# A language-model block in float32 on one core: attention units re-cut by query tile instead of by head

## The chip, the cores and the metric

The kernel runs on one core of a Trainium2 chip. The metric is the device time of one execution in microseconds (us), lower is better; the time of a kernel is the median of its runs. PE is TensorE (PEld its weight loads), DVE is VectorE, ACT is ScalarE, POOL is GpSimd, SP is SyncE, whose queue issues nearly all the transfers.

## The reference

4096 token ids (16 rows of 256) pass through an embedding, one attention layer and one routed feed-forward layer. Cut to what matters:

```
h = (emb[x] @ W + b) * sqrt(512)                      # [16, 256, 512]
n = layernorm(h)
q = n @ Wq (16 heads of 32);  k, v = n @ Wk, n @ Wv (4 KV heads of 32, each serves 4 query heads)
scores = q k^T / sqrt(32), masked to keys j <= i;  w = softmax(scores)
h = h + (w v) @ Wo
m = layernorm(h)
vecs = A m  (64 arrows of 16);  arrows = norm(vecs);  the 4 longest arrows are chosen
h = h + m @ W^T + bias + (chosen vecs / 4 through B)
```

A sequence has 256 tokens, so the window of 256 and the slope term change nothing for allowed keys.

## The kernel before, in words

A block is one sequence: 256 tokens in two tiles t of 128 (`TT = 2`), and there are 16 blocks. Products are done with operands split into a high and a low part in the type fp32r, three matmuls for one exact product; so `vec_chunk`, `base_chunk`, `delta_chunk` and `out_chunk` are three matmuls of 512 columns each. For the scores the three parts are stacked on 96 partitions (`q_stack`, `k_stack`), by transfers that SP issues (`stack_first`: five, `stack_last`: one, for each of the four KV heads c). Transposes and the product with the values (`values`) are plain float32.

The kernel is a software pipeline written out by hand. `iteration(b)` exists once for each engine and fixes the order of that engine's instructions: attention of block b, feed-forward of block f = b - 1, and embedding, q, k and v of block n = b + 1 are interwoven. Every engine runs its list in order and waits on semaphores (`after`, `wait_ge`; `free` waits until an accumulator in PSUM has been read).

Attention has two passes over the scores.

1. `score(b, h)` on PE makes the scores of head h with queries on the partitions: two matmuls, one for each query tile, both 256 keys wide, into one half of `ps_s`. `minimum` on DVE adds the mask and takes the row minimum (128 keys for tile 0, 256 for tile 1), `exps` on ACT sums the exponentials. The head h + 2 may be scored when `exps` of h has run. After eight heads `log_sums` on ACT, `make_shift` on POOL, `shift_turn` on PE, `shift_hi` and `shift_lo`, and two transfers (`stack_shift`) put the logarithm of the sum of these eight heads as two more rows into `q_stack`; after all sixteen, the same again.
2. `score_by_key(b, c, j)` makes the shifted scores with keys on the partitions, three units for each c, 512 columns each, all into the one bank `ps_t`: j = 0 and j = 1 take key tile 0 and both query tiles of two heads, j = 2 takes key tile 1 and query tile 1 of all four heads. `mask_out` on DVE masks what is on the diagonal (256 columns for j < 2, 512 for j = 2), `prob_out` on ACT takes the exponential into `work`. A unit starts when `prob_out` of the unit before has run. `values(b, c)` multiplies with v: four head groups side by side in the array, 256 columns for key tile 0 and 128 for key tile 1; `o_hi`, `o_lo` split the result for `out_chunk`.

`residual` and `out_chunk` build h1 in `ps_vec`; `stats`, `rstd_ffn` (POOL), `norm_x`, `x_turn`, `x_hi`, `x_lo` make the normalized input of the feed-forward; `square`, `norms`, `choose`, `route_arrows`, `sum_arrows`, `spread` (POOL), `u_turn`, `ut_hi`, `ut_lo` and `finish` are its routing, and `gram_product`, `variance`, `rstd_attn` (POOL), `e_scale`, `e2_turn` normalize the next block.

The six weight matrices of 1 MB arrive through two staging buffers while the first blocks run: `load_piece(i)` on SP, `split(i)` on ACT (high part) and on POOL (low part). `load_piece(i)` for i >= 2 waits for the POOL half of `split(i - 2)`.

Of the kernel before, what the change touches and what calls it, by code (L numbers as in the profile page):

```python
# [13 lines left out]
P = 128  # L14
HEADS = 16
KV = 4
# [7 lines left out]
def tower_kernel(nc, ids, emb, w_tok, b_tok, w_q, w_k, w_v, w_o, a_t, b_t, w_t, bias, out):  # L24
# [24 lines left out]
    with ExitStack() as ctx:  # L49
# [48 lines left out]
        prob0 = work[:, 0:4 * D].rearrange("p (i g q) -> p i g q", i=2, g=GROUP)  # L98
        prob1 = work[:, 4 * D:6 * D].rearrange("p (i g q) -> p i g q", i=2, g=GROUP)
# [38 lines left out]
        row_min = sb("row_min", [P, KV, GROUP, TT])  # L138
        row_sum = sb("row_sum", [P, KV, GROUP, TT])
# [6 lines left out]
        ot_h = sb("ot_h", [P, KV, S], F32R)  # L146
        ot_l = sb("ot_l", [P, KV, S], F32R)

        we_low = ot_h[:, :, :].rearrange("p c s -> p (c s)")[:, 0:D]
        m_low = ot_l[:, :, :].rearrange("p c s -> p (c s)")[:, 0:QKV]  # L150
# [124 lines left out]
        heads = [(c, g) for c in range(KV) for g in range(GROUP)]  # L275
# [13 lines left out]
        def _(sp):  # L289
# [40 lines left out]
            stack_high(we_a, we_b, we_stacked)  # L330
            stack_low(we_a, we_b, we_low, we_stacked)

            def stack_first(b, c):

                after_apart(sp, tp_done, b - 1, 3 * KV, 3 * c + 3)
# [23 lines left out]
            def stack_shift(b, p):  # L359
                after_apart(sp, shiftl_ready, b, 2, p + 1)  # L360
                for row, part in ((STACK, shift_h), (STACK + 1, shift_l)):
                    dst = q_stack[row:row + 1, 2 * p:2 * p + 2, :, :, :].rearrange("o c g t q -> o (c g t) q")
# [6 lines left out]
            def iteration(b):  # L369
                f, n = b - 1, b + 1  # L370
                attn, ffn, more = live(b), live(f), live(n)
                fresh = more and not first(n)
                if more:
                    stack_first(n, 0)
                if ffn:
                    store(f, 0)
                if more:
                    stack_last(n, 0)
                    stack_first(n, 1)
                if isinstance(b, int) and b == 0:  # L380
                    load_piece(5)
                if isinstance(n, int) and n == 0:
                    load_piece(2)
                if more:
                    stack_last(n, 1)
                    stack_first(n, 2)
                    stack_last(n, 2)
                if isinstance(n, int) and n == 0:
                    load_piece(3)
                if more:  # L390
                    stack_first(n, 3)
                if ffn:
                    store(f, 1)
                if more:
                    stack_last(n, 3)
                    stack_shift(n, 0)
                if isinstance(n, int) and n == 0:
                    load_piece(4)
                if more:
                    stack_shift(n, 1)  # L400
# [13 lines left out]
        def _(pool):  # L414
# [45 lines left out]
            def make_shift(b, p):  # L460
# [3 lines left out]
                                        row_min[:, 2 * p:2 * p + 2, :, :].rearrange("p c g t -> p (c g t)"),  # L464
                                        ALU.subtract).then_inc(shift_part, 1)
                nc.gpsimd.tensor_tensor(missed[:, p, :], missed[:, p, :],
                                        row_sum[:, 2 * p:2 * p + 2, :, :].rearrange("p c g t -> p (c g t)"),
# [35 lines left out]
            def iteration(b):  # L503
                f, n = b - 1, b + 1
                attn, ffn, more = live(b), live(f), live(n)
                fresh = more and not first(n)
                if ffn:
# [5 lines left out]
                if fresh:  # L513
                    double(n)
# [4 lines left out]
                if ffn:  # L519
                    spread(f, 0)  # L520
                if fresh:
                    rstd_attn(n)
                if isinstance(b, int) and b == 0:
                    split(2)
                if ffn:
                    add_bias(f, 0)
                if isinstance(n, int) and n == 0:
                    split(1)
                if ffn:
                    add_bias(f, 1)  # L530
                if attn:
                    make_shift(b, 1)
                if ffn:
                    spread(f, 1)
                if isinstance(b, int) and b == 0:
                    split(3)
                if live(n + 1):
                    gather(n + 1)
                if fresh:
# [20 lines left out]
        def _(act):  # L560
# [15 lines left out]
            def e2_hi(b):  # L576
# [5 lines left out]
                nc.scalar.copy(e2_b[0:120, :], ps_o[:, :][0:120, S:2 * S]).then_inc(e2b_ready, 1)  # L582
                nc.scalar.copy(e2_a[:, :], ps_o[:, :][:, 0:S]).then_inc(e2h_ready, 1)

            def k_hi(b):
# [3 lines left out]
                nc.scalar.mul(k_h[:, :], ps_o[:, :][:, 0:S], -1.0).then_inc(kh_ready, 1)  # L589

            def q_hi(b, i):
                for c in range(KV):
# [3 lines left out]
                               (ps_vec[:, 0, :], ps_vec[:, 1, :])[i]).then_inc(qh_ready, 1)  # L596

            def v_out(b):
                after(act, pv_done, b - 1, KV, KV)
                act.wait_ge(v_done, b + 1)  # L600
                nc.scalar.copy(v_tok[:, :, :],
                               ps_turn[:, :][:, :].rearrange("p (t n) -> p t n", t=TT)[:, :, KD:2 * KD]).then_inc(v_ready, 1)

            def exps(b, h):
                c, g = heads[h]
                after_apart(act, min_ready, b, HEADS, h + 1)

# [950 lines left out]
```

## Time and profile before

| | us |
|---|---|
| median of 3 runs | 899.21 (897.65 to 901.82) |
| the profiled execution, its own time | 897.85 |
| its span, first to last instruction | 896.1 |
| PE busy in the span | 854.1 |
| DVE, ACT, POOL busy | 647.6, 536.0, 257.2 |

The span has three parts: about 89 us of setup and of the first block, then whole iterations of about 51.6 us, then the feed-forward of the last block. An engine that is idle while PE works costs nothing unless PE waits for it later.

### The profile page before, as it was taken

How to read it: one execution, taken by the hardware profiler on the slowest of the kernel's cores; microseconds unless marked ns; L12 is line 12 of the kernel's file. 1: busy time of each engine (PE TensorE's matmuls, PEld its weight loads, DVE VectorE, ACT ScalarE, POOL GpSimd, SP SyncE). 2: the span in 40 equal slices, each digit the busy share in tenths (PEclk: the TensorE clock that was granted, in tenths of full speed). 3: DMA queues.
4: the chain of work that ended last, by engine and by line, in shares of the span. 5: the costliest groups of instructions: out<-in, count | busy, mean ns of one | idle time of the engine just before them, and what ended most of it. 6: DMA issues, size and time to landing. Idle time of an engine off the chain costs nothing.

```text
span 896.1 us, 18895 instructions
## 1 busy us (share of the span) xinstructions
PE 854.1 (95%) x4964; PEld 673.3 (75%) x4964; DVE 647.6 (72%) x1965; ACT 536.0 (60%) x1724; POOL 257.2 (29%) x407
## 2 busy tenths in 40 slices
PE   4378999999999999999999999999999999999998
PEld 2255878788787878788787878878787887878666
DVE  3365868779686877869687777968677796868654
ACT  2577756566665656666665566656656666656421
POOL 2437322314132321413132141413223141323112
PEclk9658999999999999999999999999999999999999
DMA  6725040220404022030403113040311204040000
GB/s 205 191 62 138 2 98 20 58 59 7 109 1 98 18 64 52 20 95 1 98 18 79 37 39 76 1 107 9 86 30 48 67 5 111 1 98 19 14 12 23
DMA packets 31274, 51.05 MB, mean 57 GB/s; under 512 B 8696, under 2 KB 16888, under 8 KB 31252
## 3 DMA queue, kind: packets, MB, share of 16 engines
q1 hardware_dynamic: 30164, 49.48, 21.4%
q0 software_dynamic: 1088, 1.31, 0.9%
q8 instruction: 10, 0.16, 0.1%
q14 instruction: 12, 0.10, 0.0%
HBM read 9.60 MB, written 8.39 MB: 20 GB/s over the span
## 4 chain that ended last, share of the span: by engine, by line
PE 89%; DVE 3%; ACT 3%; DMA 2%; issue 1%; POOL 1%; SPq 0%; DVEq 0%; POOLq 0%; ACTq 0%
PE ps_vec L1275 20%; PE ps_acc L1316 19%; PE ps_acc L1287 10%; PE ps_vec L1241 9%; PE ps_s L1176 7%; PE ps_t L1195 4%; PE ps_turn L1218 3%; PE ps_o L1218 3%; PE ps_t L1199 2%; PE ps_o L1255 2%; PE ps_turn L1306 2%; PE ps_o L1306 2%; PE ps_vec L1232 1%; PE ps_vec L1117 1%; PE ps_vec L1116 1%
## 5 line engine op out<-in xcount | busy, mean ns | idle before, releaser
L633 ACT ACTIVATE work<-ps_t 128x512 f32<-128x512 f32 x192 | 115.9, 603 | 115.3 <-DVE ps_t L878 113.8
L878 DVE TENSOR_TENSOR ps_t<-ps_t,mask_t 128x256 f32<-128x256 f32 (+1 forms) x192 | 100.0, 521 | 101.5 <-PE ps_t L1195 61.9
L608 ACT ACTIVATE ps_s<-ps_s,row_min 128x128 f32<-128x128 f32 x256 | 88.6, 346 | 85.4 <-DVE row_min L862 83.6
L1176 PE MATMUL ps_s<-k_stack,q_stack 96*128 96x256 f32 x512 | 110.8, 300 | 17.0 <-DMA q_stack<-q_l 9.5
L1176 PEld LDWEIGHTS ps_s<-k_stack,q_stack 96*128 96x128 f32 x512 | 94.9, 196 | 42.2 <-DMA q_stack<-q_l 10.1
L862 DVE CUSTOM_DVE_ANT_0 ps_s<-ps_s,mask 128x256 f32<-128x256 f32 x256 | 118.7, 464 | 0.0
L610 ACT ACTIVATE ps_s<-ps_s,row_min 128x256 f32<-128x256 f32 x256 | 114.5, 447 | 0.0
L859 DVE CUSTOM_DVE_ANT_0 ps_s<-ps_s,mask 128x128 f32<-128x128 f32 x256 | 75.6, 295 | 47.5 <-PE ps_s L1176 43.1
L1275 PE MATMUL ps_vec<-at_h,xt_h 128*128 128x512 f32 x256 | 106.0, 414 | 1.5 <-DVE shared_a L932 1.4
L493 POOL TENSOR_TENSOR shared_a<-shared_a 128x1024 f32<-128x1024 f32 x32 | 62.0, 1936 | 150.7 <-DVE shared_a L939 150.7
L1316 PE MATMUL ps_acc<-bt_h,ut_h 128*128 128x512 f32 x256 | 100.8, 394 | 0.1
L1316 PE MATMUL ps_acc<-bt_h,ut_l 128*128 128x512 f32 x256 | 100.8, 394 | 0.0
L1316 PE MATMUL ps_acc<-bt_l,ut_h 128*128 128x512 f32 x256 | 100.6, 393 | 0.0
L1275 PE MATMUL ps_vec<-at_h,xt_l 128*128 128x512 f32 x256 | 100.5, 393 | 0.0
L1275 PE MATMUL ps_vec<-at_l,xt_h 128*128 128x512 f32 x256 | 100.2, 391 | 0.0
L476 POOL TENSOR_SCALAR var_eps<-mean_var 128x1 f32<-128x1 f32 x32 | 7.3, 228 | 264.5 <-DVE mean_var L890 264.5
L663 ACT ACTIVATE shared_a<-ps_vec 128x512 f32<-128x512 f32 x64 | 38.1, 595 | 46.0 <-PE ps_vec L1275 43.9
L939 DVE TENSOR_REDUCE shared_a<-shared_a 128x16 f32<-128x1024 f32 x32 | 60.8, 1900 | 0.1
L1195 PE MATMUL ps_t<-q_stack,k_stack 98*128 98x512 f32 x128 | 56.5, 441 | 1.6 <-ACT work L633 1.1
L1287 PE MATMUL ps_acc<-wt_h,xt_h 128*128 128x512 f32 x128 | 55.6, 434 | 2.3 <-DVE shared_a L952 1.6
L1316 PEld LDWEIGHTS ps_acc<-bt_h,ut_l 128*128 128x128 f32 x256 | 48.1, 188 | 10.9
L1275 PEld LDWEIGHTS ps_vec<-at_h,xt_l 128*128 128x128 f32 x256 | 48.1, 188 | 10.8
(165 smaller groups left out, 2018.9 us busy)
## 6 DMA issues: line engine op xcount, KB each, us to landing
q_stack<-q_h SPq DMA_DIRECT2D x128, 128.0 KB, 2.3
q_stack<-q_l SPq DMA_DIRECT2D x64, 128.0 KB, 2.3
out<-shared_a SPq DMA_DIRECT2D x32, 256.0 KB, 2.0
k_stack<-k_h SPq DMA_DIRECT2D x128, 32.0 KB, 1.9
shared_a<-a_t SPq DMA_DIRECT2D x2, 1024.0 KB, 7.9
k_stack<-k_l SPq DMA_DIRECT2D x64, 32.0 KB, 1.8
shared_a<-b_t SPq DMA_DIRECT2D x2, 1024.0 KB, 6.0
work<-w_q SPq DMA_DIRECT2D x4, 256.0 KB, 3.8
```

Source lines behind the costliest of these rows:

```text
L608: nc.scalar.activation(ps_s[:, h % 2, 0:P], ps_s[:, h % 2, 0:P], ACT.Exp, scale=-1.0, bias=row_min[:, c, g, 0:1], accum_out=row_sum[:, c, ...
L610: nc.scalar.activation(ps_s[:, h % 2, S:2 * S], ps_s[:, h % 2, S:2 * S], ACT.Exp, scale=-1.0, bias=row_min[:, c, g, 1:2], accum_out=row_su ...
L633: nc.scalar.activation(dst.rearrange("p g q -> p (g q)"), ps_t[:, :], ACT.Exp, scale=-1.0).then_inc(prob_ready, 1)
L859: nc.vector.tensor_tensor_reduce(out=ps_s[:, h % 2, 0:P], in0=ps_s[:, h % 2, 0:P], in1=mask[:, P:S], scale=1.0, scalar=LARGEST, op0=ALU.ad ...
L862: nc.vector.tensor_tensor_reduce(out=ps_s[:, h % 2, S:2 * S], in0=ps_s[:, h % 2, S:2 * S], in1=mask[:, :], scale=1.0, scalar=LARGEST, op0= ...
L878: nc.vector.tensor_tensor(tiles, tiles, mask_t[:, :].unsqueeze(1).broadcast_to([P, 2 if j < 2 else GROUP, P]), ALU.add).then_inc(masked, 1)
L1176: mm = nc.tensor.matmul(ps_s[:, h % 2, t * S:(t + 1) * S], q_stack[0:STACK, c, g, t, :], k_stack[0:STACK, c, :], start=True, stop=True)
L1195: nc.tensor.matmul(ps_t[:, :], k_stack[0:SHIFTED, c, 0:P], q_stack[0:SHIFTED, c, 2 * j:2 * j + 2, :, :].rearrange("p g t q -> p (g t q)"), ...
L1241: mm = nc.tensor.matmul(ps_vec[:, t, :], lhs[:, c, tok], rhs[:, w], start=False, stop=(c == DC - 1 and j == 2))
L1275: mm = nc.tensor.matmul(ps_vec[:, n, :], lhs[:, t, c, :], rhs[:, w], start=(c == 0 and j == 0), stop=(c == DC - 1 and j == 2))
L1287: mm = nc.tensor.matmul(ps_acc[:, :], lhs[:, t, c, :], rhs[:, c * D:(c + 1) * D], start=(c == 0 and j == 0), stop=False)
L1316: mm = nc.tensor.matmul(ps_acc[:, :], lhs[:, k, :], rhs[:, w], start=False, stop=(k == RC - 1 and j == 2))
```

## The change

- **Scores by pairs.** `score(b, k)` now takes one query tile of two heads: `pairs` lists all eight pairs of tile 0 first, then the eight of tile 1. The matmuls of tile 0 are 128 keys wide, those of tile 1 256. `minimum` and `exps` follow. The first `shift` is thus that of tile 0 of all sixteen heads, the second that of tile 1.
- **Units of four heads.** j = 0 is key tile 0 with query tile 0, j = 1 key tile 0 with query tile 1 (nothing to mask: `mask_out` is left out and `prob_out` waits for the matmul), j = 2 as before. The order is the four j = 0 units, then (0,1), (0,2), (1,1), (1,2) and so on. Still twelve of 512 columns, still through one bank.
- **Values in three groups.** `values(b, i)` takes four units: tile 0 of all c, then tile 1 of c = 0, 1, then of c = 2, 3. All its matmuls are 128 columns wide. `o_hi` and `o_lo` are three, one of 512 columns and two of 256.
- **Banks.** `ps_o` and `ps_turn` change places in several steps; half of q goes to `ps_o`.
- **Orders.** All five lists are written anew. On SP the loads of the weights stand behind the stacks of block 0, together with the transfers that stack the embedding weights.

```diff
+        pairs = [(t, c, g) for t in range(TT) for c in range(KV) for g in (0, 2)]
+        units = [(c, 0) for c in range(KV)] + [(c, j) for c in range(KV) for j in (1, 2)]
+        on_diagonal = [u for u in units if u[1] != 1]
+        NV = 3
...
             def load_piece(i):
+                if i == 2:
+                    stack_residual()
...
-                after_apart(sp, tp_done, b - 1, 3 * KV, 3 * c + 3)
+                after_apart(sp, tp_done, b - 1, NU, 2 * c + 6)
...
+            def score(b, k):
+                t, c, g = pairs[k]
+                if (t, g) == (0, 0):
+                    pe.wait_ge(stacked[c], b * n_stack + n_stack)
+                after(pe, exp_ready, b, NH, k - 1)
+                n = (t + 1) * P
+                for i in range(2):
+                    mm = nc.tensor.matmul(ps_s[:, k % 2, i * S:i * S + n], q_stack[0:STACK, c, g + i, t, :],
+                                          k_stack[0:STACK, c, 0:n], start=True, stop=True)
...
+            def score_by_key(b, c, j):
+                u = units.index((c, j))
+                if u in (0, 4):
+                    pe.wait_ge(shifted, b * n_shift + (32 if u == 0 else 64))
+                after(pe, prob_ready, b, NU, u)
...
+            def values(b, i):
+                pe.wait_ge(prob_ready, b * NU + 4 * i + 4)
+                for u in range(4 * i, 4 * i + 4):
+                    for g in range(GROUP):
+                        mm = nc.tensor.matmul(ps[rows, cols], v_tok[:, int(j == 2), HD * c:HD * (c + 1)],
+                                              prob[:, u % 6, g, :], start=(j < 2), stop=(j != 1), ...)
```

The new order of SP: `stack_shift(b, 0)`, `load_piece(3)` and `(4)` in block 0, `stack_shift(b, 1)`, `load_piece(5)`, then the stacks of the next block with `store(f, 0)` between them, `load_piece(2)` behind the stacks of block 0, `store(f, 1)`.

The new order of PE in one iteration, with what comes from the attention of b in capitals (S score, K score_by_key, V values, O out_chunk, R residual) and that of block n with a prime:

```
vec00 S8 vec01 S9 vec02-04 S10 shift_turn0 vec05-06 S11 vec07 S12 x_turn1 e_turn base00-02
S13 K(0,0) base03 S14 gram vec10-12 S15 vec13-15 K(1,0) u_turn00 vec16-17 u_turn01 delta00-02
e2_turn shift_turn1 K(2,0) delta03-05 k K(3,0) delta06 q0 q1 delta07 R0 K(0,1) V0 K(0,2)
base10-11 R1 K(1,1) u_turn10 O00 K(1,2) O10 u_turn11 O20 K(2,1) base12 S'0 base13 K(2,2) S'1
O30 delta10 V1 K(3,1) S'2 S'3 delta11-12 K(3,2) delta13-14 O01 V2 S'4 delta15 x_turn0' O11 S'5
O21 O31 delta16 S'6 S'7 v delta17
```

On ACT, in iteration -1: `split(0)`, `split(1)`, `exps(0, 0)` to `exps(0, 5)`, `split(2)`, `exps(0, 6)`, `exps(0, 7)`; iteration 0 begins with `log_sums(0, 0)`. On DVE, `x_lo(f, 1)` now stands between `choose(f, 0)` and `route_arrows(f, 0)`, and `e_scale`, `ut_lo(f, 0, 1)`, `choose(f, 1)` follow `norms(f, 1, 1)` at once.

## Rows read from the trace of the kernel before

**Rows 1.** The page, busy time of each engine.
```profile
PE 854.1 (95%) x4964; PEld 673.3 (75%) x4964; DVE 647.6 (72%) x1965; ACT 536.0 (60%) x1724; POOL 257.2 (29%) x407
```

**Rows 2.** One iteration: stretch, length, busy of each engine, PEclk, DMA share, GB/s.
```profile
372.94:424.57 51.63, 51.57 (x310) 41.24 (x308) 39.98 (x123) 32.59 (x108) 14.15 (x25) 1.00 0.20 50
```

**Rows 3.** PE in order of time: start, duration, line, shapes; one iteration.
```profile
372.94 0.27 PE L1186 MATMUL ps_turn<-ident,shift 128*16 128x128 f32 x1
373.28 0.47 PE L1287 MATMUL ps_acc<-wt_h,xt_h 128*128 128x512 f32 x1
373.59 0.39 PE L1287 MATMUL ps_acc<-wt_l,xt_h 128*128 128x512 f32 x1
373.82 0.40 PE L1287 MATMUL ps_acc<-wt_h,xt_l 128*128 128x512 f32 x1
...
424.57 0.27 PE L1186 MATMUL ps_turn<-ident,shift 128*16 128x128 f32 x1
```

**Rows 4.** PE, a pair of scores and the Gram product, from narrow windows.
```profile
408.27 0.40 PE L1176 MATMUL ps_s<-k_stack,q_stack 96*128 96x256 f32 x2
408.51 0.57 PE L1134 MATMUL ps_o<-gram,e_scaled 76*128 76x76 f32 x4
...
408.58 0.50 PE L1134 MATMUL ps_o<-gram,e_scaled 76*128 76x76 f32 x3
...
408.69 0.39 PE L1134 MATMUL ps_o<-gram,e_scaled 76*128 76x76 f32 x2
...
408.98 0.47 PE L1275 MATMUL ps_vec<-at_h,xt_h 128*128 128x512 f32 x1
```

**Rows 5.** PE around one call of values; the x8 and x4 rows are its end.
```profile
324.98 0.39 PE L1199 MATMUL ps_t<-q_stack,k_stack 98*128 98x512 f32 x1
325.31 0.86 PE L1218 MATMUL ps_o<-work,v_tok 128*32 128x256 f32 x16
...
325.76 0.40 PE L1218 MATMUL ps_o<-work,v_tok 128*32 128x128 f32 x8
...
325.87 0.29 PE L1218 MATMUL ps_o<-work,v_tok 128*32 128x128 f32 x4
...
326.09 0.50 PE L1287 MATMUL ps_acc<-wt_h,xt_h 128*128 128x512 f32 x1
```

**Rows 6.** Steps of routing and e_scale: groups (count, busy, mean ns), then two in time.
```profile
L663 ACT ACTIVATE shared_a<-ps_vec 128x512 f32<-128x512 f32 x64 | 38.1, 595 | 46.0 <-PE ps_vec L1275 43.9
L914 DVE TENSOR_REDUCE shared_a<-shared_a 128x32 f32<-128x512 f32 x64 | 43.2, 675 | 4.0 <-ACT shared_a L663 4.0
L834 DVE TENSOR_TENSOR e_scaled<-e_tok,rstd 128x304 f32<-128x304 f32 x16 | 17.9, 1119 | 0.0
...
402.74 0.69 DVE L902 TENSOR_TENSOR xt_l<-ps_o,xt_h 128x512 fp32r<-128x512 f32 x1 [0.36 <-ACT xt_h L654]
...
407.63 1.20 DVE L932 TENSOR_TENSOR shared_a<-ps_vec,shared_a 128x1024 f32<-128x1024 f32 x1
```

**Rows 7.** The page, the two row minima of a head on DVE.
```profile
L862 DVE CUSTOM_DVE_ANT_0 ps_s<-ps_s,mask 128x256 f32<-128x256 f32 x256 | 118.7, 464 | 0.0
...
L859 DVE CUSTOM_DVE_ANT_0 ps_s<-ps_s,mask 128x128 f32<-128x128 f32 x256 | 75.6, 295 | 47.5 <-PE ps_s L1176 43.1
```

**Rows 8.** Block 0: SP, PE and ACT in order of time; transfers to landing (KB, us).
```profile
24.77 1.19 SPq L342 DMA_DIRECT2D k_stack<-k_h  x2
...
28.53 1.23 SPq L342 DMA_DIRECT2D k_stack<-k_h  x2
...
47.58 0.38 PE L1186 MATMUL ps_o<-ident,shift 128*16 128x128 f32 x1
...
48.90 1.89 ACT L674 CAST at_h<-shared_a 128x2048 fp32r<-128x2048 f32 x1
...
88.93 0.44 PE L1275 MATMUL ps_vec<-at_h,xt_h 128*128 128x512 f32 x1
...
shared_a<-w_t SPq DMA_DIRECT2D x1, 1024.0 KB, 7.0
```

More of the change, by code:

```diff
@@ L273, in tower_kernel @@
         n_shift = 2 * 2 * 16
-        heads = [(c, g) for c in range(KV) for g in range(GROUP)]
+        pairs = [(t, c, g) for t in range(TT) for c in range(KV) for g in (0, 2)]
+        NH = len(pairs)
+        units = [(c, 0) for c in range(KV)] + [(c, j) for c in range(KV) for j in (1, 2)]
+        NU = len(units)
+        on_diagonal = [u for u in units if u[1] != 1]
+        NM = len(on_diagonal)
+        NV = 3
         pieces = []
@@ L777, in iteration @@
                 if attn:
-                    o_hi(b, 3)
+                    prob_out(b, 3, 2)
                 if isinstance(b, int) and b == 0:
                     split(5)
+                if attn:
+                    o_hi(b, 2)
                 if more:
                     exps(n, 3)
+                if attn:
+                    x_hi(b, 0)
+                if more:
+                    exps(n, 4)
+                    exps(n, 5)
+                if isinstance(n, int) and n == 0:
+                    split(2)
+                if more:
+                    exps(n, 6)
+                    exps(n, 7)
+                if attn:
+                    h1_out(b, 1)
                 if fresh:
@@ new lines, in minimum @@
+            def minimum(b, k):
+                t, c, g = pairs[k]
+                after_apart(dve, s_done, b, NH, k + 1)
+                for i in range(2):
+                    part = ps_s[:, k % 2, i * S:i * S + (t + 1) * P]
+                    mm = nc.vector.tensor_tensor_reduce(out=part, in0=part, in1=mask[:, (1 - t) * P:S],
+                                                        scale=1.0, scalar=LARGEST, op0=ALU.add, op1=ALU.min,
+                                                        accum_out=row_min[:, t, c, g + i:g + i + 1])
+                mm.then_inc(min_ready, 1)
@@ L983, in iteration @@
                     mask_out(b, 0, 0)
+                    minimum(b, 14)
+                    minimum(b, 15)
+                if fresh:
+                    variance(n)
                 if ffn:
                     norms(f, 1, 0)
+                    ut_lo(f, 0, 0)
                 if attn:
-                    minimum(b, 13)
+                    mask_out(b, 1, 0)
+                if ffn:
+                    norms(f, 1, 1)
                 if fresh:
@@ L1213, in values @@
-                ps = (ps_o[:, :], ps_turn[:, :], ps_turn[:, :], ps_o[:, :])[c]
-                for t in range(TT):
+                elif i == 1:
+                    free((utl_ready, b - 1, 2 * TT, 3), (otl_ready, b, NV, 1))
+                else:
+                    free((utl_ready, b - 1, 2 * TT, 4), (ql_ready, b + 1, 2, 2))
+                ps = (ps_turn[:, :], ps_turn[:, :], ps_o[:, :])[i]
+                for u in range(4 * i, 4 * i + 4):
+                    c, j = units[u]
+                    cols = slice((c if i == 0 else c % 2) * P, (c if i == 0 else c % 2) * P + P)
@@ L1377, in iteration @@
                 if attn:
-                    score(b, 13)
+                    score_by_key(b, 1, 0)
                 if ffn:
@@ L1431, in iteration @@
                 if attn:
-                    score_by_key(b, 2, 0)
-                    values(b, 1)
-                    residual(b, 1)
-                    score_by_key(b, 2, 1)
-                    out_chunk(b, 0, 0)
+                    score_by_key(b, 2, 2)
+                if more:
+                    score(n, 1)
+                if attn:
+                    out_chunk(b, 3, 0)
                 if ffn:
```

637 lines of the change are left out of this document (294 added, 343 removed).

## Prediction, made before the changed kernel was run

> **What bounds the kernel now.** I read the page's busy times first: PE 854.1 of 896.1 us, DVE 72%, ACT 60% [rows 1]. So PE is the bound and the others have room on the mean. The busy times of one whole iteration say it more sharply: PE is busy 51.57 of 51.63 us at the full clock, DVE 39.98, ACT 32.59 [rows 2]. The feed-forward of block 0 begins only at 88.93 [rows 8]; before that PE waits again and again, as the steps of block 0 below show. So the kernel is 15 iterations that PE fills, and a first block that waits. The timeline of PE gives the period: from one second `shift_turn` to the next 372.94 to 424.57, 51.63 us [rows 3].
>
> A busy PE can still be held up, because a matmul that waits for its weights counts as busy. The starts show it. Matmuls of 512 columns follow each other in 0.23 us (373.59 to 373.82), but the step out of `shift_turn` is 0.34 and the next 0.31 [rows 3]. The first is a wait (`base_chunk(f, 1, 0)` needs `finish(f, 0)`), the second is the weight load that was not done ahead. A normal exit from such a transpose costs 0.03 and then 0.31, so this place loses 0.31 us in each iteration. What the reader is to see: PE can gain by fewer columns, fewer changes of mode, and fewer of these places; nothing else moves a whole iteration.
>
> **Scores.** Before, 32 matmuls of 256 keys; a pair takes 0.24, 0.12 each [rows 4]. Now 16 of them have 128 keys. By columns they would take half. But each still has its own load of 128 weight columns, and no row shows such a matmul of 128. The nearest are the four of the Gram product, 76 columns wide, with 128 weight columns: steps of 0.07 and then 0.11 [rows 4]. They stream less than mine and yet do not fall below 0.11 once the first is past, so the load sets the step. I take 0.11: 16 x 0.01 = 0.16 us an iteration. The bound from below is 0.07: 16 x 0.05 = 0.8 us. From above it is 0.12, no gain. The Trainium skill (TensorE: Matmul & The Clock Gate, LDWEIGHTS) puts a load at the number of weight columns over 1.2, 107 ns for 128; the trace's 0.11 agrees.
>
> **Values.** A call before: the step into it is 0.33 in place of 0.23 (0.10 lost), 325.31 to 326.09 is 0.78, and one late weight load follows it, 0.08 as in [rows 3]: 0.96 [rows 5]. Four calls are 3.84. In it a pass of 128 columns takes 0.11 for all four head groups together (325.76 to 325.87), one of 256 twice that, and the way out 0.11 more than a pass (325.87 to 326.09). Now a call is four units, each two passes of 128: 8 x 0.11, 0.02 at the first, 0.11 out, 0.10 in, 0.08 behind: 1.19, three calls 3.57. Gain 0.27, say 0.3. The columns are the same; what goes is one entry and exit. It costs 16 more matmuls, which come as 32 instructions, since each is recorded twice (x16 for 8). Should PE not be fed so fast, a pass is above 0.11; at 0.14 the gain is gone.
>
> **Waits that go.** `base_chunk(f, 1, 0)` stands 5.7 us of PE work further from `shift_turn(b, 1)`, behind `values(b, 0)`. On DVE `finish(f, 0)` is also later, but by my walk (below) it ends about 0.3 before PE asks. Gain 0.3 us.
>
> **Waits that come.** I walked the five new lists through one iteration with the durations of the rows, from each release to the next in order. It closes at about 50.8 us, with three close places.
>
> 1. `e2_turn`. From the end of `vec_chunk(f, 1, 7)`: 0.2 to its release, `square` 0.60, `norms` 0.68, `e_scale` 1.12 [rows 6], about 0.1 for the handings on: 2.7 us. PE has `u_turn` (0.46) and nine matmuls (2.08) in between: 2.54. Then `shift_turn(b, 1)` goes to `ps_o` and so waits for `ut_lo(f, 0, 1)`, which is behind `e_scale`. Both waits are 0.1 to 0.2, each with a late weight load: 0.4 us that was not there.
> 2. `vec_chunk(f, 1, 0)` waits for `route_arrows(f, 0)`. Before, that ended at 408.83 and PE began at 408.98, 0.15 us to spare [rows 4, 6]. Now `x_lo` (0.69) is ahead of it on DVE, and PE has a transpose of four, a unit and a score more (0.9) before it. About 0.3 to spare.
> 3. `vec_chunk(f, 0, 4)` waits for `norm_x(f, 1)`, which now follows `stats`, `finish` and `minimum(b, 8)`. About 0.3 to spare.
>
> Before had such places too, worth about 0.5 us an iteration beside the 0.31: they go with the old order. So I set waits that come equal to these, 0.5 against 0.5. Bounds: none of the new ones, gain 0.5; each of three twice as long, loss 0.7.
>
> The mask loses work (four units need none: DVE -0.7 us, and 0.7 us less from unit to unit there). It is hidden by PE in whole iterations and costs or gives nothing. The same for `o_hi` and `o_lo`. The stacks of the next block are needed earlier, because all four c are now read by the eighth pair; six issues take 3.76 us (24.77 to 28.53 [rows 8]), the last begins when `score_by_key(b, 3, 2)` is done, and by my walk lands some 2 us before `score(n, 6)`. It is free while those 2 us last.
>
> Sum for a whole iteration: 0.16 + 0.3 + 0.3 = 0.8 us, 51.6 to 50.8. It counts for 15 of the 16 blocks: 12 us.
>
> **The first block.** Here the loads move. Before, the second load stands between the stacks and delays them. Now the four stacks go at once, 4 x 3.76 from 24.4: 39.5; four transfers of `stack_residual` (about 2.9) follow, and the load goes out at 42.4. A load of this size takes about 7.0 [rows 8], so it lands at 49.4. ACT stands at `split(2)` before `exps(0, 6)` and takes nothing else. `split` is 1.89: 51.3. Then two `exps` (1.4), `log_sums` (0.5) and `make_shift` (1.4): the first `shift_turn` at 54.6, against 47.58 [rows 8], 7 us late. What is late next: `exps(0, 8)` and all scores of tile 1, then the second shift, then the eight units of tile 1. Part comes back, since four units are done by then, four units are faster by 0.7, and the late loads cost less. I walked this part too: feed-forward of block 0 begins 4 to 5 us after the 88.93 of before. The walk is coarse, so 1 to 10. I take 5. The end of the program changes by under 1 us; I set it at nothing.
>
> Sum: span 896.1 - 12 + 5 = 889.1; own time 897.85 - 7 = 890.9. The median shown is 1.4 above the profiled execution, so 892.2, and I predict 892.
>
> **Rivals.**
>
> - **Short scores really are short** (0.12). If loads hide behind the 512-column neighbours, a score costs 0.07: 0.64 us an iteration beyond my 0.16, 9.6 us in all: 882. For it: the first step of 0.07. Against it: the two loads of a pair have only 0.05 us of streaming between them. The Trainium skill (TensorE: Matmul & The Clock Gate, Back-to-back issue gap) has 81 ns for 128 columns with their loads; by that the time would be about 885.
> - **The gain is spent** (0.26). The first block loses 10, not 5, and the close places 2 and 3 fall short by 0.1, which costs 0.2 each with the load: -12 + 10 + 6: 903 at the worst, 896 to 901 if half of that is so. For it: PE has 0.3 us or less to spare at both.
> - **DVE becomes late in the first half** (0.12), the other side. The tile-1 pairs all lie between `vec00` and `vec15`. Each is two minima of 0.464, against 0.295 + 0.464 for a head [rows 7], eight of them where seven heads were: 7.4 against 5.3 us of busy time, beside routing. The place is `route_arrows(f, 0)` before `vec_chunk(f, 1, 0)`. If it is late by d over the 0.3 to spare, PE loses d + 0.1 for 15 iterations. It takes back the 7 us at d = 0.4, and makes the kernel slower by 0.5% at d = 0.7: 904. Against it: DVE is idle about 12 us in an iteration, part of it there.
>
> **How the numbers follow.** My forecast (884 to 895) has 0.50, short scores 0.12, the spent gain 0.26, late DVE 0.12. About 0.5% (4.5 us) can be told from no change here: under 894.7 is faster, over 903.7 slower. Faster: 0.50 + 0.12, 0.62. Same: the spent gain, 0.26. Slower: 0.12. The range takes in the low price of the scores and the spent gain: 880 to 901.
>
> **What would show it.** Right: period near 50.8; score pairs of tile 0 at 0.22; three calls of values of about 1.0 inside; no step over 0.23 into `base_chunk(f, 1, 0)`; short waits at `e2_turn` and `shift_turn`; the first `shift_turn` near 54.6, with ACT idle for the transfer before `split(2)`. Wrong: pairs at 0.14 to 0.18; waits of PE for `route_arrows`, `x` or `exps` in each iteration; a first block that ends past 99.

## The result, and the profile after

The changed kernel takes 890.38 us (median of 4 runs, 889.30 to 890.98), against 899.03 for the kernel before (4 runs): ratio 0.990, 95% interval 0.9884 to 0.9917. That is 1% faster, and more than no change would show. The profiled execution took 890.98 us by its own time. Its page (span; then busy time of each engine, share of the span, instructions) and one whole iteration (length; busy us and instructions of each engine; clock; DMA):

```profile
span 889.2 us, 19695 instructions
...
PE 838.6 (94%) x5476; PEld 676.5 (76%) x5476; DVE 629.3 (71%) x1885; ACT 531.4 (60%) x1708; POOL 258.5 (29%) x407
```

```profile
370.88:421.79 50.91, 50.81 (x341) 41.36 (x341) 38.93 (x118) 32.28 (x106) 14.23 (x25) 1.00 0.21 51
```

PE is still the bound and busy for 50.81 of 50.91 us; the iteration was 51.63 [rows 2]. Where the 6.9 us of span went is seen best from the start of the feed-forward, `vec_chunk(f, 0, 0)`, in every iteration: it is the beginning of that iteration's list on PE. The rows below are the last iteration with attention and the feed-forward of the last block behind it, first of the kernel before, then of the changed one:

```profile
811.00:860.10 49.10, 47.27 (x268) 35.47 (x266) 31.97 (x85) 24.35 (x74) 9.75 (x16) 1.00 0.05 18
860.10:896.10 36.00, 30.72 (x140) 24.09 (x140) 16.64 (x26) 5.71 (x10) 7.14 (x6) 1.00 0.04 16
```

```profile
807.45:853.80 46.35, 45.97 (x299) 36.66 (x298) 32.51 (x77) 24.87 (x74) 9.91 (x17) 1.00 0.04 13
853.80:889.20 35.40, 30.23 (x141) 24.19 (x139) 16.17 (x25) 5.28 (x10) 7.01 (x6) 1.00 0.06 23
```

| stretch | before | after | difference |
|---|---|---|---|
| to the first `vec_chunk(0, 0, 0)` | 88.93 | 93.84 | +4.9 |
| 14 iterations to the one of block 15 | 722.0 | 713.6 | -8.4 |
| last iteration with attention | 49.1 | 46.35 | -2.8 |
| feed-forward of block 15 | 36.0 | 35.4 | -0.6 |

The "period" below is the mean of the twelve iterations between the third and the fifteenth of these starts: 51.60 before, 50.89 after. The first two iterations gained nothing: 51.03 and 51.82 before, 51.48 and 51.43 after.

Block 0, which [rows 8] show for before (start, duration; on SP two of the transfers):

```profile
25.50 1.19 SPq L354 DMA_DIRECT2D k_stack<-k_h  x2
...
43.74 0.51 SPq L321 DMA_DIRECT2D shared_a<-a_t  x1
...
48.86 1.90 ACT L697 CAST at_h<-shared_a 128x2048 fp32r<-128x2048 f32 x1 [7.37 <-DMA shared_a<-a_t]
...
54.93 0.41 PE L1207 MATMUL ps_o<-ident,shift 128*16 128x128 f32 x1
```

ACT stands idle for 7.37 us for the load, and the first shift is 7.3 us later than the 47.58 of before.

### The profile page after: what moved, and what is told of

It reads as the page before. It is cut to its first block, busy times and chain, and to the rows that moved or that the text cites. A ratio compares the mean times of both kernels' runs of the same rounds, so it can differ in the third digit from the quotient of the medians.

```text
span 889.2 us, 19695 instructions
## 1 busy us (share of the span) xinstructions
PE 838.6 (94%) x5476; PEld 676.5 (76%) x5476; DVE 629.3 (71%) x1885; ACT 531.4 (60%) x1708; POOL 258.5 (29%) x407
## 4 chain that ended last, share of the span: by engine, by line
PE 88%; SPq 4%; DMA 2%; ACT 2%; DVE 2%; issue 1%; POOL 0%; POOLq 0%; ACTq 0%; DVEq 0%
PE ps_vec L1291 20%; PE ps_acc L1332 20%; PE ps_acc L1303 9%; PE ps_vec L1257 9%; PE ps_s L1197 6%; PE ps_t L1218 6%; PE ps_turn L1235 4%; SPq L354 2%; PE ps_o L1235 2%; SPq L361 2%; PE ps_turn L1322 1%; PE ps_o L1322 1%; PE ps_o L1136 1%; PE ps_o L1137 1%; PE ps_turn L1141 1%
## 5 line engine op out<-in xcount | busy, mean ns | idle before, releaser
L888 DVE CUSTOM_DVE_ANT_0 ps_s<-ps_s,mask 128x256 f32<-128x256 f32 (+1 forms) x512 | 171.5, 381 | 134.3 <-PE ps_s L1197 131.7
L619 ACT ACTIVATE ps_s<-ps_s,row_min 128x256 f32<-128x256 f32 (+1 forms) x512 | 201.9, 395 | 84.2 <-DVE row_min L888 82.5
L1197 PEld LDWEIGHTS ps_s<-k_stack,q_stack 96*128 96x128 f32 x512 | 91.4, 198 | 49.3 <-ACT ps_s L619 16.6
L902 DVE TENSOR_TENSOR ps_t<-ps_t,mask_t 128x512 f32<-128x512 f32 x128 | 88.3, 690 | 56.2 <-PE ps_t L1218 56.1
L1197 PE MATMUL ps_s<-k_stack,q_stack 96*128 96x256 f32 (+1 forms) x512 | 99.1, 288 | 23.0 <-ACT ps_s L619 13.5
L619 ACT ACTIVATION_READ_ACCUMULATOR ps_s<-ps_s,row_min 128x1 f32 x512 | 104.1, 203 | 0.0
L1218 PE MATMUL ps_t<-q_stack,k_stack 98*128 98x512 f32 x192 | 82.6, 430 | 1.6 <-ACT work L651 1.3
L888 DVE DVE_READ_ACCUMULATOR2_ANT row_min<- 128x1 f32 x512 | 71.8, 140 | 0.0
L1257 PE MATMUL ps_vec<-wo_h,ot_h 128*128 128x512 f32 x128 | 56.3, 440 | 0.0
L1291 PEld LDWEIGHTS ps_vec<-at_h,xt_h 128*128 128x128 f32 x256 | 48.3, 189 | 8.8 <-issue 1.8
```

The costliest lines, as they stand in the source:

```text
L619: mm = nc.scalar.activation(part, part, ACT.Exp, scale=-1.0, bias=row_min[:, t, c, g + i:g + i + 1], accum_out=row_sum[:, t, c, g + i:g + ...
L888: mm = nc.vector.tensor_tensor_reduce(out=part, in0=part, in1=mask[:, (1 - t) * P:S], scale=1.0, scalar=LARGEST, op0=ALU.add, op1=ALU.min, ...
L902: nc.vector.tensor_tensor(tiles, tiles, mask_t[:, :].unsqueeze(1).broadcast_to([P, GROUP, P]), ALU.add).then_inc(masked, 1)
L1197: mm = nc.tensor.matmul(ps_s[:, k % 2, i * S:i * S + n], q_stack[0:STACK, c, g + i, t, :], k_stack[0:STACK, c, 0:n], start=True, stop=True)
L1218: nc.tensor.matmul(tiles, keys, q_stack[0:SHIFTED, c, :, int(j > 0), :], start=True, stop=True).then_inc(tp_done, 1)
L1257: mm = nc.tensor.matmul(ps_vec[:, t, :], lhs[:, t, c, :], rhs[:, w], start=False, stop=(c == DC - 1 and j == 2))
```

## The experiments

Ratios are against the kernel before, run on the same chip in the same series. "First start" is the start of `vec_chunk(0, 0, 0)`, in us like the period.

| kernel | median us | ratio (95%) | first start | period |
|---|---|---|---|---|
| changed kernel | 890.4 | 0.990 (0.9884 to 0.9917) | 93.84 | 50.89 |
| a1, split behind the shift | 886.2 | 0.985 (0.9834 to 0.9867) | 90.37 | 50.88 |
| a2, 256 keys for tile 0 | 891.6 | 0.9914 (0.9897 to 0.993) | 93.61 | 50.96 |
| a5, 64 keys for tile 0 | 890.4 | 0.9907 (0.989 to 0.9923) | 94.51 | 50.75 |
| a3, logarithms first | 891.2 | 0.991 (0.9893 to 0.9926) | 94.07 | 50.88 |
| a4, values halved | 900.7 | 1.0014 (1.0005 to 1.0024) | 93.75 | 51.63 |
| a6, load before residual | 890.3 | 0.9903 (0.9881 to 0.9926) | 93.30 | 50.90 |
| a7, shift turned later | 890.2 | 0.9906 (0.989 to 0.9923) | 94.10 | 50.79 |
| a9, a minimum ahead | 904.5 | 1.0064 (1.0048 to 1.0081) | 94.38 | 51.77 |
| a11, a7 and the bias moved | 886.9 | 0.9857 (0.9836 to 0.9879) | 94.87 | 50.52 |
| a12, a1 and a11 | 881.8 | 0.9809 (0.9789 to 0.9828) | 88.55 | 50.53 |
| b1, before, finish early | 920.1 | 1.0234 (1.0217 to 1.0251) | 89.55 | 52.83 |
| c1, before, bias moved | 894.6 | 0.9954 (0.9938 to 0.997) | 89.84 | 51.27 |

**a1: the load and the first block.** In ACT's list of the iteration -1 and 0:

```diff
-                if isinstance(n, int) and n == 0:
-                    split(2)
                 if more:
                     exps(n, 6)
...
                     shift_hi(b, 0)
+                if isinstance(b, int) and b == 0:
+                    split(2)
```

> The changed kernel (890.4 us, span 889.2, feed-forward of block 0 from 93.84), but ACT's split(2) stands behind shift_hi(0, 0) and no longer ahead of exps(0, 6). Theory (the prediction's): the first block lost its 4.9 us because ACT stood for the load before those two exponentials. Then the first shift_turn comes back from 54.9 to about 48, the feed-forward of block 0 begins at 89 to 91, and the time falls by 3 to 5 us: 885.5 to 887.5. Rival: the block is late because all pairs of tile 1 and the second shift now come after the first shift; then only 1 to 2 us come back, feed-forward at 92 to 93, 888.5 to 889.5.

```profile
49.42 0.41 PE L1208 MATMUL ps_o<-ident,shift 128*16 128x128 f32 x1
...
90.37 0.40 PE L1292 MATMUL ps_vec<-at_h,xt_h 128*128 128x512 f32 x1
```

The first row is the first `shift_turn`, the second the first start. The shift comes 5.5 us earlier and the feed-forward 3.5, the span is 3.6 shorter. ACT's place for `split(2)` was 3.5 of the 4.9 us; 1.4 belong to the rest of the order.

**a6: the same load, by its place on the queue.**

```diff
-                if i == 2:
-                    stack_residual()
...
                     load_piece(2)
+                    stack_residual()
```

> The changed kernel, but the third load (piece 2) is issued ahead of the four transfers of stack_residual, which take 2.9 us on the queue. Theory (the prediction's chain: stacks, residual, load, split, exponentials, shift): load and all behind it come 2.9 us earlier, the first shift_turn at 52.0 where it was 54.9, feed-forward of block 0 at 91.5 to 92.5 where it was 93.8, time 888 to 889. Rival (the load takes longer when it shares the DMA engines with the stacks, or residual(0, 0) waits for we_stacked): no gain, 890 to 891.

```profile
40.59 0.59 SPq L318 DMA_DIRECT2D shared_a<-a_t  x1
41.24 0.83 SPq L325 DMA_DIRECT2D we_b<-we_a  x1
...
48.17 1.90 ACT L695 CAST at_h<-shared_a 128x2048 fp32r<-128x2048 f32 x1 [6.76 <-DMA shared_a<-a_t]
```

Issued 3.15 us earlier, used only 0.7 earlier: from issue to `split` it took 7.6 us and not 5.1, with the four transfers issued behind it. The feed-forward of block 0 began 0.5 earlier and the time stayed, as the rival said. What moves the block is where ACT waits.

**a2 and a5: what a narrow score costs.** a2 sets the width of tile 0 back to 256 keys, a5 to 64 (the scores of keys 64 to 127 of tile 0 are left out, and `ps_s` is cleared once).

```diff
-                    mm = nc.tensor.matmul(ps_s[:, k % 2, i * S:i * S + n], q_stack[0:STACK, c, g + i, t, :],
-                                          k_stack[0:STACK, c, 0:n], start=True, stop=True)
+                    mm = nc.tensor.matmul(ps_s[:, k % 2, i * S:i * S + S], q_stack[0:STACK, c, g + i, t, :],
+                                          k_stack[0:STACK, c, :], start=True, stop=True)
```

```diff
+            nc.vector.memset(ps_s[:, :, :], 0.0)
...
-                n = (t + 1) * P
+                n = S if t else P // 2
```

> The changed kernel, but the matmuls of tile 0's scores keep 256 keys; the upper 128 columns are written and never read. Theory of the prediction (the weight load sets the step at 0.11, columns give 0.01 each): 0.16 us more in an iteration, period 50.89 to 51.05, 893. Theory from the trace of the changed kernel (a pair costs 0.20 where 256 keys cost 0.24): 0.28 to 0.32 more, period 51.2, 895. If short scores saved nothing, the time stays at 890.4.

> The changed kernel, but tile 0's scores are taken for 64 keys only (those of keys 64 to 127 are left out, their columns keep old contents; the columns are cleared once at the start). With 256 keys the period was 50.96, with 128 keys 50.89. Theory (the weight load sets the step, columns below 256 give almost nothing): period 50.85 to 50.9, time 890 to 891. Rival (a step also falls with its columns, as the 0.06 between the two matmuls of a short pair seems to say): 0.03 less for each of 16, 0.4 an iteration, period 50.5, 884.

A pair of scores between matmuls of 512 columns, with the two starts behind it; the changed kernel, then a2, then a5:

```profile
384.75 0.34 PE L1197 MATMUL ps_s<-k_stack,q_stack 96*128 96x128 f32 x2
384.92 0.45 PE L1303 MATMUL ps_acc<-wt_h,xt_h 128*128 128x512 f32 x1
385.20 0.40 PE L1303 MATMUL ps_acc<-wt_l,xt_h 128*128 128x512 f32 x1
```

```profile
384.48 0.40 PE L1197 MATMUL ps_s<-k_stack,q_stack 96*128 96x256 f32 x2
384.71 0.39 PE L1303 MATMUL ps_acc<-wt_h,xt_h 128*128 128x512 f32 x1
384.94 0.40 PE L1303 MATMUL ps_acc<-wt_l,xt_h 128*128 128x512 f32 x1
```

```profile
384.27 0.31 PE L1198 MATMUL ps_s<-k_stack,q_stack 96*128 96x64 f32 x2
384.41 0.48 PE L1304 MATMUL ps_acc<-wt_h,xt_h 128*128 128x512 f32 x1
384.73 0.39 PE L1304 MATMUL ps_acc<-wt_l,xt_h 128*128 128x512 f32 x1
```

The reader is to look past the pair. For 256, 128 and 64 keys it gets shorter with its columns (medians 0.238, 0.172, 0.140 us), but the matmul behind it then holds its place longer (0.232, 0.285, 0.317). Together 0.470, 0.457, 0.457: from 256 to 128 keys a pair gains 0.013 us, from 128 to 64 nothing. The weight loads (PEld) say why. In these three places the loads for the two matmuls behind the pair start 0.109 and 0.114 us after the load ahead of each, with 128 keys and with 64 alike, and 0.117 and 0.116 with 256. They do not come closer together as the scores get narrower, so a shorter pair is paid back. The whole iteration gains 0.07 from 256 to 128. My reading of the changed trace before a2 (0.3 an iteration) had stopped at the pair and was wrong. a5's period is 0.14 shorter than the changed kernel's although these places give nothing: 0.09 of it is a shorter wait at `shift_turn(b, 1)`, where the step is 0.28 us in place of 0.38, and why that wait got shorter stays open.

**a4: what a call of values costs.**

```diff
-                    values(b, 0)
+                    values(b, 0, 0)
                     score_by_key(b, 0, 2)
+                    values(b, 0, 1)
...
+                    values(b, 1, 0)
...
                     delta_chunk(f, 1, 0)
...
-                    values(b, 1)
+                    values(b, 1, 1)
```

> The changed kernel, but calls 0 and 1 of values are each issued in two halves, with score_by_key(b, 0, 2) and delta_chunk(f, 1, 0) between them: the same matmuls, two entries and exits of tiled matmuls more in an iteration. The prediction's price for one: 0.10 in, 0.11 out, 0.08 for the late weight load behind it, 0.29. Theory: 0.58 us more in an iteration, period 51.5, 899 to 900. Rival (entries and exits are cheap, the gain of the values came from elsewhere): under 0.2 us more in an iteration, at most 893.

The first half of a call takes two of its four units, the second half the other two. The period is 0.74 longer, 0.37 for each further entry and exit. In the second call it is all to be seen: two halves of 0.574 against one of 1.011 (+0.14), 0.10 more into the half that was added and 0.10 behind it, 0.34. In the first call the step to `score_by_key` behind the half is 0.18 longer than in the second, a wait that the half no longer covers.

**a3: who releases the second shift.** In the changed kernel `shift_turn(b, 1)` comes 0.38 us behind the last transpose of `e2_turn` and not 0.11. PE, then POOL and DVE in order of time:

```profile
421.41 0.27 PE L1142 MATMUL ps_turn<-ident,e_scaled 128*120 128x128 f32 x1
421.79 0.27 PE L1207 MATMUL ps_o<-ident,shift 128*16 128x128 f32 x1
...
420.05 0.57 POOL L473 TENSOR_TENSOR shift<-log_sum,row_min 128x16 f32<-128x16 f32 x1 [1.62 <-ACT missed L628]
...
421.39 0.27 POOL L482 TENSOR_SCALAR shift<-shift 128x16 f32<-128x16 f32 x1 [0.20 <-POOL shift L480]
421.63 1.28 POOL L497 TENSOR_TENSOR shared_a<-h,bias_rows 128x512 f32<-128x512 f32 x1
...
420.07 0.47 DVE L861 TENSOR_TENSOR e_scaled<-e_tok,rstd 128x304 f32<-128x304 f32 x1
420.45 0.68 DVE L972 TENSOR_TENSOR ut_l<-ps_o,ut_h 128x512 fp32r<-128x512 f32 x1
...
421.74 1.22 DVE L955 TENSOR_SCALAR shared_a<-shared_a 128x64 f32<-128x64 f32 x1
```

`ut_lo` ends at 421.13, 0.4 us before PE asks; POOL's last step of `make_shift` ends at 421.66. So POOL releases it, and in each of the twelve iterations PE begins 0.13 us behind POOL's end. The test was to give POOL its input earlier and DVE later:

```diff
-                if ffn:
-                    square(f, 1, 1)
                 if attn:
                     log_sums(b, 1)
+                if ffn:
+                    square(f, 1, 1)
```

> The changed kernel, but ACT does log_sums(b, 1) ahead of square(f, 1, 1), so that POOL's make_shift(b, 1) starts 0.5 us earlier, and the squares, and behind them norms, e_scale and ut_lo(f, 0, 1) on DVE, 0.4 us later. Theory from the trace of the changed kernel (shift_turn(b, 1) waits for POOL's last step of make_shift): the 0.27 us at shift_turn goes, the period falls from 50.89 to 50.6, 886 to 887. Theory of the prediction (it waits for ut_lo(f, 0, 1), behind e_scale): the wait grows by 0.4 us, period 51.2 to 51.3, 896.

Neither came. The wait at the shift fell from 0.27 to 0.11, but `e2_turn` now waits 0.17, since `e_scale` ends at 420.97 where PE could have begun at 420.86 (in the changed kernel it ends at 420.54, and PE begins at 421.09): the sum is the same, and so is the time. What is left of the wait at the shift is no longer POOL's: there `ut_lo` ends last, at 421.57, and PE begins at 421.63. In the changed kernel the releases by DVE and by POOL lie 0.5 us apart, and an edit that puts one 0.5 earlier and the other 0.4 later gives nothing.

**a7 and a11: take it away for good.** a7 gives PE work in between and touches no release; a11 adds to it a move on POOL.

```diff
-                    shift_turn(b, 1)
                     score_by_key(b, 2, 0)
+                    shift_turn(b, 1)
...
-                if ffn:
-                    add_bias(f, 1)
...
                     spread(f, 1)
+                    add_bias(f, 1)
```

> The changed kernel, but PE issues score_by_key(b, 2, 0) between e2_turn and shift_turn(b, 1), so that PE has 0.23 us of work while POOL ends make_shift. With log_sums first the wait only passed from shift_turn to e2_turn; here e2_turn's release is not touched. Theory: the 0.27 us of wait goes and one more change between transposes and matmuls (0.08 to 0.11) comes: period 50.70 to 50.75, time 887 to 888. Rival (shift_hi, later by 0.25 on ACT, holds e2_hi and with it k_product): the wait is found again at k_product, 890 to 891.

> The kernel with shift_turn(b, 1) later (period 50.79, 890.2 us, a new wait of 0.18 us at k_product), and POOL does add_bias(f, 1) behind spread(f, 1). In both traces DVE's tensor_scalar of choose(f, 1) takes 1.06 to 1.22 us where it runs beside add_bias on POOL, and 0.195 elsewhere; behind it stand shift_lo, mask_out and e2_lo, for which k_product waits. Theory (the two engines hold each other up there): the tensor_scalar takes 0.2, e2_lo ends 0.35 us or more earlier, the wait at k_product goes, period 50.6, 887 to 888. Rival (the operation is long for another reason, its place or its operands): it stays above 1 us, and period and time stay.

a7 is between the two: 0.10 a period. The place at the shift costs 0.36 us less (the wait of 0.27 and the late weight load behind it), but 0.18 is found again as a wait at `k_product`, which needs `e2_lo` on DVE, and 0.05 as its late load. The edit only moved PE's wait down the list. What holds `e2_lo` up is the `tensor_scalar` of `choose(f, 1)` (L955): 1.06 us in a7 and 1.22 in the changed kernel, where it ends 0.05 behind `add_bias` on POOL (421.63 to 422.91, above). a11, DVE and PE at the same place:

```profile
370.63 0.20 DVE L954 TENSOR_SCALAR shared_a<-shared_a 128x64 f32<-128x64 f32 x1
371.33 0.28 DVE L894 TENSOR_TENSOR shift_l<-ps_o,shift_h 16x128 fp32r<-16x128 f32 x1 [0.51 <-ACT shift_h L633]
371.54 0.70 DVE L901 TENSOR_TENSOR ps_t<-ps_t,mask_t 128x512 f32<-128x512 f32 x1
372.15 0.41 DVE L867 TENSOR_TENSOR e_b<-ps_turn,e_b 96x256 fp32r<-96x256 f32 x1
```

```profile
372.62 0.39 PE L1331 MATMUL ps_acc<-bt_h,ut_l 128*128 128x512 f32 x1
372.85 0.28 PE L1135 MATMUL ps_turn<-e_a,m_a 128*128 128x256 f32 x1
```

The operation takes 0.20 (longest of 32: 0.196), DVE has half a microsecond to spare, and `k_product` follows in a plain 0.23. The period falls by another 0.27, of which 0.25 is the wait at `k_product` and the late load behind it.

**c1: the same on the kernel before.** DVE's `e_scale` took 1.12 us in the mean there [rows 6] and 0.47 in the changed kernel, with the same operands. The shortest of its 16 in the kernel before is 0.461. POOL's `add_bias` ran beside it in the one and not in the other.

```diff
                 if ffn:
+                    add_bias(f, 0)
+                    add_bias(f, 1)
                     spread(f, 0)
...
-                    add_bias(f, 0)
...
-                    add_bias(f, 1)
```

> The kernel before, but POOL does add_bias(f, 0) and add_bias(f, 1) ahead of spread(f, 0), in a stretch in which it is idle for 8 us, and no longer at 362.71 to 365.48, beside e_scale on DVE (1.08 us at 363.26). From there DVE has no idle time until finish(f, 0), for which base_chunk(f, 1, 0) waits 0.31 us. Theory (e_scale is long only because POOL works beside it, and the wait at base_chunk is the end of that chain): e_scale takes 0.46, finish ends 0.6 earlier, the step into base_chunk is 0.03 and not 0.34, period 51.60 to 51.3, time 894 to 895. Rival 1 (e_scale costs 1.1 for its own reasons, the price that the prediction used): e_scale and time stay, 899. Rival 2 (e_scale falls, but finish then waits for delta_chunk(f, 0, 7) on PE): e_scale 0.46, period 51.5 to 51.6, 897 to 899.

```profile
363.00 0.47 DVE L832 TENSOR_TENSOR e_scaled<-e_tok,rstd 128x304 f32<-128x304 f32 x1
...
371.76 0.69 DVE L950 TENSOR_TENSOR shared_a<-ps_acc,shared_a 128x512 f32<-128x512 f32 x1
```

```profile
372.68 0.27 PE L1184 MATMUL ps_turn<-ident,shift 128*16 128x128 f32 x1
372.71 0.47 PE L1285 MATMUL ps_acc<-wt_h,xt_h 128*128 128x512 f32 x1
373.02 0.39 PE L1285 MATMUL ps_acc<-wt_l,xt_h 128*128 128x512 f32 x1
```

The theory holds: `e_scale` 0.47, `finish` 0.43 earlier with respect to the shift (0.6 was expected), the step into `base_chunk` 0.03 where it was 0.34 [rows 3], period 0.33 shorter, 894.6 us. The wait at `base_chunk` was POOL's, ten microseconds up DVE's list.

**b1: the same wait, by brute force.** The kernel before, on DVE:

```diff
+                    finish(f, 0)
                     sum_arrows(f, 1)
-                    finish(f, 0)
```

> The kernel before, but DVE does finish(f, 0) ahead of sum_arrows(f, 1), so that it ends 1.9 us ahead of base_chunk(f, 1, 0). Theory (the prediction's 0.31 us for this wait): the step into base_chunk falls from 0.34 to 0.03, period 51.60 to 51.3, time 894 to 895. Rival (sum_arrows, later by 0.6, makes spread and u_turn(f, 1, 0) late, or the wait passes to the next place): 898 to 900.

```profile
379.24 0.69 DVE L952 TENSOR_TENSOR shared_a<-ps_acc,shared_a 128x512 f32<-128x512 f32 x1 [1.34 <-PE ps_acc L1316]
```

```profile
380.15 0.27 PE L1186 MATMUL ps_turn<-ident,shift 128*16 128x128 f32 x1
380.18 0.47 PE L1287 MATMUL ps_acc<-wt_h,xt_h 128*128 128x512 f32 x1
...
382.76 0.50 PE L1195 MATMUL ps_t<-q_stack,k_stack 98*128 98x512 f32 x1 [0.95 <-ACT work L633]
```

`base_chunk` no longer waits, but DVE does: 1.34 us for `delta_chunk(f, 0, 7)`. Everything behind it is late, PE waits at the next units of scores, and the kernel loses 22 us.

**a9: how near the third rival was.** On DVE:

```diff
+                    minimum(b, 13)
                     route_arrows(f, 0)
-                    minimum(b, 13)
                     sum_arrows(f, 0)
```

> The changed kernel, but DVE does minimum(b, 13) ahead of route_arrows(f, 0) and not behind it, which puts route_arrows off by some 0.75 us. In the changed kernel it ends at 411.83 and PE begins vec_chunk(f, 1, 0) at 412.02. Theory of the prediction's third rival (late by d over what is to spare, PE loses d + 0.1 in 15 iterations): 0.6 to 0.8 an iteration, period 51.5 to 51.7, time 900 to 902, at the old time or slower. If DVE had hidden room there, under 0.2 an iteration: below 894.

```profile
416.84 0.57 PE L1154 MATMUL ps_o<-gram,e_scaled 76*128 76x76 f32 x4
418.12 0.47 PE L1291 MATMUL ps_vec<-at_h,xt_h 128*128 128x512 f32 x1 [0.72 <-DVE shared_a L960]
```

```profile
416.76 1.22 DVE L960 TENSOR_TENSOR shared_a<-ps_vec,shared_a 128x1024 f32<-128x1024 f32 x1
```

`route_arrows` ends 1.14 us behind the start of the Gram product, where the changed kernel had 0.17 (411.83 and 411.66): 0.97 later. PE loses 0.92 there and 0.88 in the period. So some 0.05 us was to spare in the changed kernel:

```profile
410.62 1.21 DVE L960 TENSOR_TENSOR shared_a<-ps_vec,shared_a 128x1024 f32<-128x1024 f32 x1
...
411.66 0.57 PE L1154 MATMUL ps_o<-gram,e_scaled 76*128 76x76 f32 x4
412.02 0.47 PE L1291 MATMUL ps_vec<-at_h,xt_h 128*128 128x512 f32 x1
```

These rows also show how to tell a release from a near miss. In a9 `vec_chunk(f, 1, 0)` begins 0.146 us after the end of `route_arrows`, and it does so in each of the twelve iterations: that is the time from DVE's end to PE's start when PE waited. In the changed kernel it is 0.18 to 0.20, so PE did not wait. In the kernel before it is 0.146 again: the "0.15 us to spare" of the prediction was a wait, and the step from the last Gram matmul was 0.18 there and is 0.07 now.

**a12: together.** a1 and a11.

> The edits that the runs point to together: split(2) behind shift_hi(0, 0), shift_turn(b, 1) behind score_by_key(b, 2, 0), add_bias(f, 1) behind spread(f, 1). If they add: 890.4 less 4.2 (split) less 2.5 to 3.5 (the waits of an iteration), 883 to 884. If they share a cause: 886.

They add, and a little more (a1 gave 4.2 us and a11 3.5, the sum 8.6): 881.8 us, 1.9% under the kernel before. The feed-forward of block 0 begins at 88.55, as early as before the change, and the period is that of a11.

## Why the prediction was right, and where its steps were not

The time (890.4 for 892) and the sign are right, and the mechanism is right in its main parts. That the sum is this close (span -6.9 for -7) is partly luck: the iterations gave less than forecast, and the end of the program gave what was missing.

- **The iteration: -0.8 forecast, -0.71 measured** in the settled ones. The first 14 gave 8.4 us (0.60 each) and not 11.2, because the first two gave nothing.
- **The end: an ordinary iteration and a feed-forward at nothing forecast, -3.4 measured** (-2.8 and -0.6), 2.7 more than an ordinary iteration gives. This step failed. In the last iteration, which has no next block to fill PE's list, PE waited 1.8 us in the kernel before (49.10 less 47.27 busy) and 0.4 in the changed one; I had read only the whole iterations. Two of these waits in the kernel before (us in total, times, longest):

```profile
PE ps_acc L1287 <- DVE shared_a L952: 0.7, 1, 0.7
PE ps_t L1195 <- ACT work L633: 0.4, 1, 0.4
```

They are `base_chunk(f, 1, 0)` on `finish` and a unit of scores on `prob_out`. In the changed kernel 0.3 us of wait for `route_arrows` is left.
- **Scores: -0.16 forecast, -0.07 measured** (a2). The mechanism holds and is harder than I took it: the load of 128 weight columns sets the step, and columns under 256 are all but free. One of the signs misled: a pair of tile 0 takes 0.17 us, where I had 0.22 for "right" and 0.14 to 0.18 for "wrong", because I did not look at the start behind it. The rival of short scores falls with a5. By the Trainium skill (TensorE: Matmul & The Clock Gate, Back-to-back issue gap), 81 ns for 128 columns, a pair and the start behind it would gain about 0.08 us, which is my estimate; the trace shows 0.013.
- **Values: -0.27 forecast, -0.43 read from the trace.** Inside the calls 4 x 0.787 became 3 x 1.011 (forecast 1.0), -0.12. The steps into them lose 0.48 together before (0.10 of it a wait that went with the old order) and 0.28 after, the late loads behind them 0.43 and 0.31. The mis-sized term is the entry and exit: 0.29 forecast, 0.34 to 0.37 in a4.
- **The wait at `base_chunk`: gone by the forecast (-0.3), but only -0.19 measured.** This step failed in part. In the kernel before the place cost 0.31 (c1, where it goes), and its cause was not the distance on PE alone, as I had it, but DVE's backlog from `e_scale`. In the changed kernel PE still waits for `finish(f, 0)`; one iteration, PE and then DVE:

```profile
378.05 0.49 PE L1218 MATMUL ps_t<-q_stack,k_stack 98*128 98x512 f32 x1
378.42 0.47 PE L1303 MATMUL ps_acc<-wt_h,xt_h 128*128 128x512 f32 x1
378.73 0.40 PE L1303 MATMUL ps_acc<-wt_l,xt_h 128*128 128x512 f32 x1
...
377.61 0.67 DVE L980 TENSOR_TENSOR shared_a<-ps_acc,shared_a 128x512 f32<-128x512 f32 x1
```

`finish` ends 0.146 us before PE begins, in each of the twelve iterations. The step into `base_chunk` is 0.38 (the same step behind `values(b, 1)` is 0.335), and the next is 0.31 and not 0.23: together 0.12 lost. The 0.3 us that `finish` was to be ahead in my walk did not come.
- **Waits that come: 0.4 forecast, 0.36 came, at one place and not two, and by another releaser.** The wait at `shift_turn(b, 1)` is 0.27, and its late weight load makes it 0.36 (a7). `e_scale` was priced at 1.12, a duration that held only beside `add_bias`; it took 0.47, so `e2_turn` had 0.5 us to spare. POOL's `make_shift` was not in my walk as a releaser, and it is what PE waited for. It too is longer where it meets `e_scale`: 0.57 for the first step (L473) against a median near 0.22.
- **Places 2 and 3: no wait, as forecast**, but with some 0.05 us to spare at `route_arrows` (a9) where I had 0.3. At `norm_x` it is about 0.1: it ends at 403.36, PE begins at 403.60, and 0.146 of this is the time of a release. The rival that makes the kernel slower was closer than its 0.12 says.
- **The first block: 4 to 5 us forecast, 4.9 measured**, shift at 54.93 for 54.6, and a1 shows ACT's wait as 3.5 of it. Inside, errors cancel: the load was issued 1.3 us later than forecast (43.74 for 42.4) and `split` began 5.1 us after that and not 7.0, and from the end of `split` to the shift it took 4.2 us and not 3.3.
- **Places of the old order: 0.5 an iteration forecast beside `base_chunk`, about 0.56 found**, by the steps of PE over the twelve iterations: 0.11 at `vec_chunk(f, 0, 0)` (the step behind it is 0.34 and not 0.23), 0.11 at `vec_chunk(f, 1, 0)`, 0.34 around three calls of `score_by_key` in the second half of the list. Setting them against the new waits was right in size.

Of the 0.71 us, scores, values, `base_chunk`, the old places and the new wait make 0.07 + 0.43 + 0.19 + 0.56 - 0.36 = 0.89. The changed kernel loses 0.09 of it at a place of its own (between the two matmuls of `score(b, 12)`, 0.21 for 0.12), and the last 0.1 in many small steps that no run takes apart.

## What to carry to other kernels

A duration from a trace is a price only for the neighbours it had there: before it goes into a walk, compare its shortest and its mean, and see what the other engines did beside it. A gain at a narrow matmul must be read to the second start behind it. An engine that ended shortly before PE began is not yet ahead: PE has room only beyond the 0.146 us that a release by DVE took here. Where two releases stand close together, move the waiting instruction or what slows both, and not one ahead of the other.

## What the runs showed of the hardware

- VectorE and GpSimd hold each other up. A DVE `tensor_scalar` of 128x64 took 0.195 us alone and 1.06 to 1.22 beside a POOL `tensor_tensor` of 128x512 (a7, changed kernel), and 0.20 again when that was moved (a11); a DVE `tensor_tensor` with both inputs in SBUF took 0.47 alone (c1) and 1.08 beside it (kernel before). POOL pays too: in the kernel before, the second `add_bias` met `e_scale` at its start and took 1.52 us, and 1.29 in c1, where the two no longer meet. The Trainium skill (SBUF — State Buffer, Who interferes with whom) has the port pair of the two engines as an exclusive lock; by that the one that loses waits for the other's end, and the trace agrees, with the end 0.05 us behind that of POOL. A DVE operation with one input in PSUM kept its duration (`ut_l<-ps_o,ut_h`, 0.68, at 364.26 in the kernel before, in the middle of the two `add_bias`).
- The load of 1 MB took 5.1 us from issue to use as the last transfer on the queue (changed kernel) and 7.6 with four small transfers issued behind it (a6).
- Two fp32r matmuls of 64, 128 or 256 columns between wide ones cost 0.457, 0.457 and 0.470 us with the start behind them.
- A matmul of 512 columns for which DVE was last began 0.146 us after DVE's end, within 0.002 (`finish` and `route_arrows` in the kernel before, `finish` in the changed one, `route_arrows` in a9, twelve iterations each); a transpose began 0.056 after it (a3).
